# Attention scores of a two-layer block on TensorE: two heads side by side in two 64-row tiles, keys without padding

**Profile.** The page is one execution under the profiler, slowest core; times in us unless marked ns, Lnnn a source line. Parts: engine busy times, 40 slices in busy tenths (PEclk is TensorE's granted clock), DMA queues, the critical chain, the costliest instruction groups (busy, mean ns, idle before and its releaser), DMA issues.

```text
span 703.4 us, 13533 instructions
## 1 busy us (share of the span) xinstructions
PE 633.8 (90%) x5332; PEld 427.9 (61%) x5332; DVE 455.8 (65%) x1212; ACT 322.4 (46%) x594; POOL 101.4 (14%) x157
## 2 busy tenths in 40 slices
PE   4577999998999999999998989999999997989995
PEld 2344656656666557677676655566566554767784
DVE  5689777887688424444468497858778474462436
ACT  1211555555565763344432456556546473445330
POOL 3223211122121200000100122211121010000000
PEclk9985799999999999999999999999999998789999
DMA  7545622212100000003323161140100000001202
GB/s 189 130 142 158 176 67 82 62 48 80 42 5 3 4 1 1 1 0 92 114 69 93 40 175 47 29 140 26 49 4 4 2 4 1 1 1 32 61 32 61
DMA packets 43599, 39.90 MB, mean 57 GB/s; under 512 B 5744, under 2 KB 41200, under 8 KB 43504
## 3 DMA queue, kind: packets, MB, share of 16 engines
q1 hardware_dynamic: 40464, 38.23, 19.3%
q0 software_dynamic: 3072, 0.80, 0.6%
HBM read 24.98 MB, written 14.22 MB: 56 GB/s over the span
## 4 chain that ended last, share of the span: by engine, by line
PE 68%; DVE 20%; ACT 5%; issue 3%; DMA 2%; POOL 1%; SPq 0%; DVEq 0%; ACTq 0%
PE pvb L690 10%; PE pair L773 8%; PE pair L645 8%; PE bank L764 8%; PE bank L667 7%; DVE negmax L1026 4%; PE pair L647 3%; PE bank L819 3%; PE bank L669 3%; PE pair L844 2%; PE bank L785 2%; PE bank L812 2%; DVE negmax L1028 2%; PE pair L715 2%; DVE negmax L1022 2%
## 5 line engine op out<-in xcount | busy, mean ns | idle before, releaser
L440 ACT ACTIVATE pw<-bank 128x512 f32<-128x512 f32 x320 | 175.7, 596 | 138.4 <-PE bank L669 135.2
L645 PE MATMUL pair<-kop,qop 128*128 128x384 bf16 (+3 forms) x512 | 122.6, 314 | 20.3 <-DVE negmax L1026 5.1
L667 PE MATMUL bank<-qop,kop 128*128 128x512 bf16 (+3 forms) x512 | 125.4, 305 | 2.5 <-ACT pw L440 1.7
L647 PE MATMUL pair<-bits 128*128 128x128 bf16 x512 | 97.5, 227 | 0.0
L1026 DVE TENSOR_REDUCE negmax<-pair 128x2 f32<-128x1024 f32 x64 | 78.2, 1221 | 29.1 <-PE pair L647 28.9
L669 PE MATMUL bank<-bits 128*128 128x128 bf16 x512 | 94.4, 221 | 0.0
L645 PEld LDWEIGHTS pair<-kop,qop 128*128 128x128 bf16 x512 | 51.9, 101 | 57.3 <-DVE negmax L1026 12.9
L690 PE MATMUL pvb<-pw,vaug 128*32 128x512 f32 (+3 forms) x1024 | 77.7, 445 | 1.1 <-ACT pw L440 1.1
L1177 DVE SCALAR_TENSOR_TENSOR xn<-pair,gate,xn 128x128 f32<-128x128 f32 x128 | 36.0, 344 | 65.0 <-PE pair L773 65.0
L667 PEld LDWEIGHTS bank<-qop,kop 128*128 128x128 bf16 x512 | 51.2, 100 | 40.8 <-issue 9.6
L478 ACT ACTIVATE pw<-bank,rest 128x512 f32<-128x512 f32 x64 | 43.6, 687 | 64.9 <-PE bank L764 64.6
(11 more groups left out here) (171 smaller groups left out, 860.7 us busy)
## 6 DMA issues: line engine op xcount, KB each, us to landing
qop<-scr_q SPq DMA_DIRECT2D x64, 102.0 KB
scr_q<-parts SPq DMA_DIRECT2D x48, 128.0 KB, 2.4
scr_k<-parts SPq DMA_DIRECT2D x48, 128.0 KB, 2.4
kop<-scr_k SPq DMA_DIRECT2D x64, 96.0 KB
w<-in_L_ffn_W SPq DMA_DIRECT2D x16, 256.0 KB, 3.2
x<-in_L_attn_x SPq DMA_DIRECT2D x4, 256.0 KB, 4.1
qop<-scr_m POOLq DMA_DIRECT2D x64, 6.0 KB, 1.8
w<-in_L_ffn_W SPq DMA_DIRECT2D x1, 1024.0 KB, 9.8
```

The source lines that it names most:

```text
L440: nc.scalar.activation(pw[:, (s % 2) * ST_UNITS + u,:], src[:], ACT.Exp, scale=SCALE)\
L645: mm(u[:, v, c0:c0 + n], qop[:, b % 2, head // 2, i * P:(i + 1) * P], kop[:, b % 2, head, 0:n], start=True, stop=False)
L647: last = mm(u[:, v, c0 + i * P:c0 + n], identb[:], mask_q[:], start=False, stop=True)
L667: mm(dst[:, c0:c0 + n], kop[:, b % 2, head, j * P:(j + 1) * P], qop[:, b % 2, head // 2, j * P:T], start=True, stop=False)
```

**Timings so far.**

| what | value |
|---|---|
| measured time | 700.62 us |
| profiled execution, its span | 703.4 us |
| TensorE matmul busy | 633.8 us (90%) |
| VectorE / ScalarE / GpSimd busy | 455.8 / 322.4 / 101.4 us |
| in the stretch 180 to 250 us: TensorE / VectorE / ScalarE busy | 67.60 / 49.09 / 43.09 of 70 us, granted clock 1.00 |
| the chain that ended last | PE 68%, DVE 20%, ACT 5%, issue 3% |
| score matmuls, L645 and L667 | 512 each, mean 314 and 305 ns |
| mask matmuls, L647 and L669 | 512 each, mean 227 and 221 ns |

**Task.**

```python
# 16 heads of 8 channels; layer 0 also applies RoPE to q and k
scores = jnp.einsum('bhqd,bhkd->bhqk', q, k) / jnp.sqrt(jnp.float32(HEAD_DIM))
causal = jnp.tril(jnp.ones((t, t), dtype=bool))
scores = jnp.where(causal[None, None], scores, -jnp.inf)
attn = jax.nn.softmax(scores, axis=-1)
out = jnp.einsum('bhqk,bhkd->bhqd', attn, v)
```

**Modification.** The two heads of a pair are multiplied in two 64-row tiles, each with its own 64 rows of queries and keys and its own bank; the two score matmuls of a job stand next to each other, and then come the two mask matmuls, which keep all 128 rows. There are as many matmuls, with as many columns, as before. The key operand loses its zero rows and is half as large, and the clearing of it on VectorE and GpSimd goes. Key units become five couples of two banks, of the three that there are; the order of stages in a step follows the couples. The slots of layer 1's experts get a tensor of their own.

```diff
@@ -48,8 +48,9 @@
 W_SLOTS = 4
 ST_UNITS = 10
 
-PAIR_UNITS = (((0, 0, 0),), ((0, 1, 0), (0, 3, 384)), ((1, 0, 0),), ((1, 1, 0), (1, 3, 384)),
-              ((0, 2, 0), (1, 2, 256)))
+
+COUPLES = (((0, 0, 0),), ((0, 1, 0), (0, 3, 384)), ((1, 0, 0),), ((1, 1, 0), (1, 3, 384)),
+           ((0, 2, 0), (1, 2, 256)))
...
@@ -118,7 +119,7 @@
         latn = sb("latn", [P, NI, LAT])
         vaug = sb("vaug", [P, NT, VROW])
         qop = sb("qop", [P, 2, NH // 2, T], BF16)
-        kop = sb("kop", [P, 2, NH, T], BF16)
+        kop = sb("kop", [P, 2, NH // 2, T], BF16)
         negmax = sb("negmax", [P, 2, 2, 2, NI])
         mres = sb("mres", [P, 2, 2 * NI])
         mparts = sb("mparts", [P, 2, 2, 3, 2 * NI], BF16)
...
@@ -155,11 +156,8 @@
 
         kflat = kop[:].rearrange("p a h t -> p a (h t)")
         qflat = qop[:].rearrange("p a h t -> p a (h t)")
-        NS = NE * CAPACITY
-        slots = [kflat[:, 0, k * NI * NS:(k + 1) * NI * NS].rearrange("p (i e n) -> p i e n", i=NI, e=NE)
-                 for k in range(2)]
-        slotsT = [kflat[0:CAPACITY, 1, 0:NE * T], kflat[0:CAPACITY, 1, NE * T:2 * NE * T],
-                  qflat[0:CAPACITY, 0,:], qflat[0:CAPACITY, 1,:]]
+        slots = [sb(f"slots{k}", [P, NI, NE, CAPACITY], BF16) for k in range(2)]
+        slotsT = [kflat[0:CAPACITY, 0,:], kflat[0:CAPACITY, 1,:], qflat[0:CAPACITY, 0,:], qflat[0:CAPACITY, 1,:]]
         slotsT = [t.rearrange("p (e t) -> p e t", e=NE) for t in slotsT]
         bufT = pw[:, 0:5,:].rearrange("p a n -> p (a n)").rearrange("p (e b n) -> p e b n", e=NE, b=B)
         hid1 = pw[:, 5:10,:].rearrange("p a n -> p (a n)").rearrange("p (k f n) -> p k f n", k=2, f=FC[1])
...
@@ -235,15 +232,10 @@
             for par in range(2):
                 rows = slice(par * HALF + MAX_ROW, (par + 1) * HALF)
                 sp.dma_start(qop[rows], a["tail_q"]).then_inc(tail_q, 16)
-
-            def key_tails(i):
-                for par in range(2):
-                    rows = slice(par * HALF + MAX_ROW, (par + 1) * HALF)
-                    sp.dma_start(kop[rows, i, par::2,:], a["tail_k"]).then_inc(tail_k[i], 16)
+                for i in range(2):
+                    sp.dma_start(kop[rows, i], a["tail_k"]).then_inc(tail_k, 16)
 
             sp.dma_start(wmod, a["wmod"]).then_inc(ld_mod, 16)
-            sp.wait_ge(cleared, 1)
-            key_tails(0)
             for b in range(2, B):
                 sp.dma_start(x[:, b * NI:(b + 1) * NI,:], xv[b]).then_inc(ld_x[b], 16)
...
@@ -268,7 +260,7 @@
             def load_operands(L, b):
                 if L == 0 and b < 2:
                     sp.wait_ge(tail_q, 48)
-                    sp.wait_ge(tail_k[b], 32)
+                    sp.wait_ge(tail_k, 64)
                 sp.wait_ge(scr_done[0][b], 96 * (L + 1))
                 sp.wait_ge(scr_done[1][b], 96 * (L + 1))
                 for g in range(NG):
...
@@ -280,7 +272,7 @@
                         row = par * HALF
                         sp.dma_start(qop[row:row + MAX_ROW + 3, b % 2, 2 * g:2 * g + 2,:],
                                      scr_q[b, heads].rearrange("h r t -> r h t")).then_inc(op_loaded[b % 2][g], 16)
-                        sp.dma_start(kop[row:row + MAX_ROW, b % 2, heads,:],
+                        sp.dma_start(kop[row:row + MAX_ROW, b % 2, 2 * g:2 * g + 2,:],
                                      scr_k[b, heads].rearrange("h r t -> r h t")).then_inc(op_loaded[b % 2][g], 16)
 
             for L in range(LAYERS):
...
@@ -319,12 +309,8 @@
             nc.gpsimd.memset(onesf[:], 1.0).then_inc(pool_init, 1)
             pool.wait_ge(pool_init, 2)
 
-            def clear(k):
-
-                if k == 0:
-                    nc.gpsimd.memset(vaug[:], 1.0).then_inc(pool_init, 1)
-                else:
-                    nc.gpsimd.memset(kop[:, 1, (k - 1) * 8:k * 8,:], 0.0).then_inc(pool_init, 1)
+            def clear():
+                nc.gpsimd.memset(vaug[:], 1.0).then_inc(pool_init, 1)
 
             def stat(L, half, b):
...
@@ -432,13 +418,14 @@
                     act.wait_ge(split[n], base + 2)
                     nc.scalar.activation(parts[:, n, 1,:], rot[:, n,:], ACT.Copy).then_inc(split[n], 1)
 
-            def scores_k(L, s, u):
-                src = next_bank()
+            def scores_k(L, s, k):
                 gs = L * STEPS + s
-                if u == 0 and gs >= 2:
-                    act.wait_ge(pv_done, gs - 1)
-                nc.scalar.activation(pw[:, (s % 2) * ST_UNITS + u,:], src[:], ACT.Exp, scale=SCALE)\
-                    .then_inc(weights, 1)
+                for v in range(2):
+                    src = next_bank()
+                    if k == v == 0 and gs >= 2:
+                        act.wait_ge(pv_done, gs - 1)
+                    nc.scalar.activation(pw[:, (s % 2) * ST_UNITS + 2 * k + v,:], src[:], ACT.Exp, scale=SCALE)\
+                        .then_inc(weights, 1)
 
             def max_turn(L, s):
...
@@ -635,16 +622,18 @@
                     pe.wait_ge(op_loaded[b % 2][g], 64 * (L * 2 + b // 2 + 1))
                 u = next_pair(reduced, 7 * (L * STEPS + s) + REDUCTIONS[k])
                 if k < 4:
-                    pr, tiles = k // 2, ((3, 0),) if k % 2 == 0 else ((2, 0), (0, 384))
-                    jobs = [(2 * pr + v, v, i, c0) for v in range(2) for i, c0 in tiles]
+                    jobs = [(k // 2, i, c0) for i, c0 in (((3, 0),) if k % 2 == 0 else ((2, 0), (0, 384)))]
                 else:
-                    jobs = [(h, h // 2, 1, (h % 2) * 256) for h in range(GH)]
-                for h, v, i, c0 in jobs:
-                    head = g * GH + h
+                    jobs = [(pr, 1, pr * 256) for pr in range(2)]
+                for pr, i, c0 in jobs:
                     n = (i + 1) * P
-                    mm(u[:, v, c0:c0 + n], qop[:, b % 2, head // 2, i * P:(i + 1) * P],
-                       kop[:, b % 2, head, 0:n], start=True, stop=False)
-                    last = mm(u[:, v, c0 + i * P:c0 + n], identb[:], mask_q[:], start=False, stop=True)
+                    for v in range(2):
+                        rows = slice(v * HALF, (v + 1) * HALF)
+                        mm(u[:, v, c0:c0 + n], qop[rows, b % 2, 2 * g + pr, i * P:(i + 1) * P],
+                           kop[rows, b % 2, 2 * g + pr, 0:n], start=True, stop=False)
+                    at = c0 + i * P
+                    for v in range(2):
+                        last = mm(u[:, v, at:at + P], identb[:], mask_q[:], start=False, stop=True)
                 last.then_inc(pair_full, 1)
 
             def max_turn(L, s):
...
@@ -659,15 +648,19 @@
                 b, g = divmod(s, NG)
                 if k == 0:
                     pe.wait_ge(m_in[g], 32 * (L * B + b + 1))
-                dst = next_bank(weights, ST_UNITS * (L * STEPS + s) + k + 1)
-                pr, k2 = divmod(k, 5)
-                for hh, j, c0 in PAIR_UNITS[k2]:
-                    head = g * GH + 2 * pr + hh
+                first = ST_UNITS * (L * STEPS + s) + 2 * k
+                dst = [next_bank(weights, first + v + 1) for v in range(2)]
+                jobs = COUPLES[k]
+                for nth, (pr, j, c0) in enumerate(jobs):
                     n = T - j * P
-                    mm(dst[:, c0:c0 + n], kop[:, b % 2, head, j * P:(j + 1) * P],
-                       qop[:, b % 2, head // 2, j * P:T], start=True, stop=False)
-                    last = mm(dst[:, c0:c0 + P], identb[:], mask_k[:], start=False, stop=True)
-                last.then_inc(bank_full, 1)
+                    for v in range(2):
+                        rows = slice(v * HALF, (v + 1) * HALF)
+                        mm(dst[v][:, c0:c0 + n], kop[rows, b % 2, 2 * g + pr, j * P:(j + 1) * P],
+                           qop[rows, b % 2, 2 * g + pr, j * P:T], start=True, stop=False)
+                    for v in range(2):
+                        last = mm(dst[v][:, c0:c0 + P], identb[:], mask_k[:], start=False, stop=True)
+                        if nth == len(jobs) - 1:
+                            last.then_inc(bank_full, 1)
 
             def weigh(L, s):
...
@@ -679,10 +672,10 @@
                     pe.wait_ge(pv_copied, gs)
                 pe.wait_ge(weights, ST_UNITS * (gs + 1))
                 where = {}
-                for pr in range(2):
-                    for k2, unit in enumerate(PAIR_UNITS):
-                        for hh, j, c0 in unit:
-                            where[2 * pr + hh, j] = ((s % 2) * ST_UNITS + 5 * pr + k2, c0)
+                for k2, jobs in enumerate(COUPLES):
+                    for pr, j, c0 in jobs:
+                        for v in range(2):
+                            where[2 * pr + v, j] = ((s % 2) * ST_UNITS + 2 * k2 + v, c0)
                 for j in range(NI):
                     for h in range(GH):
                         slot, c0 = where[h, j]
...
@@ -908,9 +901,6 @@
                     V.scalar_tensor_tensor(out=g, in0=sign, scalar=-1.0, in1=size,
```

(33 more changed lines are left out.)

**After the run.** Slower: a run takes 8.7% more time than it did.

The changed kernel takes 760.08 us (median, 756.79 to 766.23, 4 runs) against 700.45 us beside it; the ratio is 1.0871, 95% interval 1.082 to 1.0922. That is 59.6 us more, where 37 were forecast.

The account below looks back on a forecast made before the run. TensorE was taken to bound the attention steps: net +1.7 us a step, less some 0.3 slack, gives 1.4 us over about 30 bound steps, +42 us; with -5 us at the start, about 738 us, range 703 to 768.

Parts of the forecast that it names:

- Limit: Attention steps: TensorE is the limit, busy for 67.60 of 70 us, VectorE for 49.09; a step takes about 10.1 us.
- Overlap: Score matmuls of a step: two heads streaming side by side cut 4.3 us to 2.1, a gain of 2.1 us.
- Switches: Between 64-row score tiles and full-array masks: 32 switches a step at about 0.1 us each cost 3.2 us.
- Load of the second tile: Score jobs: the second tile's weight load delays its matmul by an estimated 0.04 us per job, 0.6 us a step.
- Slack: Attention steps: slack takes up some 0.3 us of the net +1.7 us per step, leaving 1.4 us.
- ScalarE doesn't limit: Coupling two of three banks shortens ScalarE's run-ahead, but it has over 25 us idle in 70, so no cost.
- Start: Start of the kernel: clearing of keys, 3.5 us, leaves the chain, with a little relief for the neighbours: -5 us.
- The other side: Free 64/128-row switch, nearly full overlap: a step loses 1.3 to 2.1 us, about 650 us; faster by over 1% 0.20.

**Why the prediction came out right in its direction and range, and too small.**

**The main cause.** The kernel is slower because every job of score matmuls now takes TensorE from the full array into 64-row tiles and back, and these changes of shape cost more than two heads side by side give. With the masks added inside the tiles too, as halves, which takes away 26 of the 30 changes that the change added per step, the kernel took 703.68 us instead of 760.08: 56.4 us. The second cause is that the key scores take two of three PSUM banks at once: the kernel before, with couples of banks and the new order of stages alone, took 721.3 us, 21 more; with the couples in the old order 720.13, also 21 more; with the new order and single banks 709.65, 11 more. What the two tiles and the absent clearing give back is 17.6 us, from 721.3 to 703.68. The sum, 21 - 18 + 56, gives the measured 60 by construction, as each is the distance between two neighbouring kernels; in another order they would split differently, since the terms share waits. A lower granted clock is in these distances and is no fourth cause beside them; its part is an estimated 30 of the 60 us in the profiled execution. The estimate compares steps: a step is the distance between the starts of two weighted sums that follow one another, 30 of them inside the two layers, and where both kernels had the full clock in a step, what it lost isn't the clock's.

- *Limit.* That TensorE bounds the attention steps was right for the kernel before; the chain of the changed kernel is 74% TensorE, 68% before.
- *Overlap.* Two heads were to stream side by side and give up to 2.1 us a step. On TensorE they do: with scores and masks in tiles the next matmul starts 0.22 us after a pair of 512 columns, the time that one of them took before. With both heads in one tile the kernel took 889.05 and 910.19 us. Between couples of banks on the full array and all scores and masks in tiles, the 17 steps that are at full clock in both got 1.13 us shorter.
- *Switches.* 0.1 us each, 32 a step, 3.2 us: the price was read from a 48-column transpose and a 32-row matmul in the trace of before and held, at 0.11 us. The count was near: 30 a step were added, since at some borders to other stages TensorE changed its shape before too.
- *Load of the second tile.* An estimate of 0.6 us a step; no run shows the term, as a pair starts and ends in the time of one matmul. Without it the net of the jobs is +1.3 us a step by the distances in the trace at full clock, not +1.7. The forecast without it would have been 18 us lower, about 720 us. So a part of its nearness is luck: a term that isn't there stood in the place of terms that were left out.
- *Slack.* Some 0.3 us of a step's net was to vanish in it. More did: against the couples on the full array the changed kernel needs only 0.44 us a step more, in the 14 steps that are at full clock in both. Where the rest of the +1.3 went is not shown in full.
- *ScalarE doesn't limit.* This step failed. It was argued from the 25 us that ScalarE stands idle in 70, and idle time in sum doesn't say when a bank comes free. A couple needs two free banks of three, so TensorE waits until an exponential of 0.59 us is over: 24.2 us of such waits, the longest 1.2, with couples and order alone, 1.7 before and 1.3 with the new order and single banks. It cost 21 us, 0.84 us a step at full clock, and was priced at nothing.
- *Clock.* This term was left out, at nothing and without a reason. The mean granted clock fell from 0.957 to 0.894, 163 us at half clock instead of 60; the weighted sum, untouched, is busy for 92.9 instead of 77.7 us. Of the 30 steps, the 13 at full clock before and after are 1.12 us longer, the other 17 are 2.89 us longer, and 17 times the difference makes the estimated 30 us. The estimate rests on one execution of each kernel; between runs of the changed kernel alone, 0.915 goes with 756.79 us and 0.894 with 766.23. Most of the fall comes with the tiles and not with the changes of shape: 0.942 to 0.975 with couples on the full array, 0.913 to 0.927 with scores and masks in tiles, 0.894 to 0.915 with all changes of shape. Why it falls isn't shown, since no run changed the clock and nothing else.
- *Start.* -5 us was too much: the clearing left the chain, but the first weighted sum comes 1.1 us earlier.

At full clock the forecast of 1.4 us a step was near the measured 1.12, but it was made up of other things: the jobs gave less than it said, and the couples the rest. The half of the loss that comes with the lower clock it didn't have.

The other side was a free switch and a time of about 650 us. Even with most switches gone the time was 703.68 us; TensorE then waited 37.5 us for ScalarE's exponentials and had a granted clock of 0.920. A kernel with tiles, no switches and more banks was not run, so how much of the 54 us between the two is the banks' is open. "TensorEngine Tiling (Array Packing)" of the Trainium skill warns under PSUM Bottleneck and PSUM Pressure that tiling speeds up TensorE but not the emptying of PSUM, and that row tiles write to different banks; the trace agrees, as the faster the tiles, the longer the waits, 22.5 us with all switches, 30.0 with the masks of one side in the tiles and 37.5 with those of both.

**What to carry to other kernels.**

When matmuls move to row tiles, move everything between them too: a short full-array matmul between tiled ones costs two switches of 0.11 us, more than two 128-column matmuls' own 0.11 us. Price a switch from any odd shape that the trace already has, a narrow transpose or a small contraction, by the distance between starts. And tiles that fill two banks at once need PSUM for it: with three banks in rotation the unit of hand-over counts, however idle the engine that empties them is in sum. Compare two kernels at steps of the same granted clock first: the steps at full clock had lost 1.12 us here, the others 2.89, and the mean hides that these are two losses.

**What the runs showed of the hardware beyond that.**

- A busy TensorE isn't one at full clock. In the changed kernel it has stretches of 5 us without idle time at 0.50, in the kernel before such a stretch is at 1.00, and with scores in one 64-row tile, the other half of the array idle, it got 0.72 over 237 us in which it was busy for 231.49. Over whole executions, full-array scores in the same order and couples got 0.951 to 0.975, scores and masks in two tiles 0.913 to 0.927, scores in two tiles and masks on the full array 0.894 to 0.915, scores in one tile 0.794 and 0.808. The large steps down come with the two tiles and with both heads in one tile, a small one with the switches. Each of these kernels differs from the next in more than one thing that TensorE does, so which of them the clock follows isn't shown.
- The switch costs 0.11 us at either level of the clock, while columns take twice as long at the lower one: 0.32 and 0.54 us for two 512-column matmuls side by side and a switch.
- With scores and masks in tiles, an estimated 65 us less work on TensorE at full clock brought 17.6 us against the same couples on the full array. At full clock it was 1.13 us a step, 34 us over 30 steps; the clock, 0.955 against 0.920, and longer waits, 37.5 against 24.2 us, go with the rest.
